# Two group attentions joined into one pipeline of sixteen tiles, with the weights replaced in place

**Profiler page.** The page is one execution under the profiler, slowest core; times in us unless marked ns, Lnnn a source line. Parts: engine busy times, 40 slices in busy tenths (PEclk is TensorE's granted clock), DMA queues, the critical chain, the costliest instruction groups (busy, mean ns, idle before and its releaser), DMA issues. The chain is left out here.

```text
span 2335.3 us, 54471 instructions
## 1 busy us (share of the span) xinstructions
PE 2087.2 (89%) x22556; PEld 1723.9 (74%) x22556; DVE 1442.4 (62%) x3140; ACT 1042.8 (45%) x2044; POOL 510.9 (22%) x530
## 2 busy tenths in 40 slices
PE   6999999999999999698886489999859999948884
PEld 4777777777777776577775389999758999947763
DVE  6666666666666665388898555554434554526885
ACT  3656566666666655144444234243223342413442
POOL 1000000000000000134443223343312334324642
PEclk9999999999999999899998789999879999979996
DMA  7001021010101010221200210000021000021000
GB/s 250 15 10 50 16 90 44 17 46 17 44 17 46 10 38 21 104 66 38 66 19 9 106 49 12 20 12 12 11 100 52 30 16 29 12 75 52 10 10 19
DMA packets 59990, 97.16 MB, mean 42 GB/s; under 512 B 7720, under 2 KB 50480, under 8 KB 57392
## 3 DMA queue, kind: packets, MB, share of 16 engines
q1 hardware_dynamic: 53760, 71.98, 9.5%
q10 hardware_dynamic: 5984, 21.69, 2.4%
HBM read 70.45 MB, written 23.20 MB: 40 GB/s over the span
## 5 line engine op out<-in xcount | busy, mean ns | idle before, releaser
L734 DVE CUSTOM_DVE_ANT_0 a_sm<-psum,a_strip 128x1024 f32<-128x1024 f32 x256 | 311.8, 1218 | 33.0 <-PE psum L577 33.0
L662 ACT ACTIVATE a_sm<-a_sm,a_mn 128x1024 f32<-128x1024 f32 x256 | 293.4, 1146 | 29.5 <-DVE a_mn L734 29.3
L667 ACT ACTIVATE a_pT<-psum 128x512 f32<-128x512 f32 x256 | 152.9, 597 | 302.5 <-PE psum L590 302.5
L590 PEld LDWEIGHTS psum<-ident,a_sm 128*128 128x128 f32 x2048 | 219.8, 141 | 83.6 <-issue 57.5
L590 PE MATMUL psum<-ident,a_sm 128*128 128x128 f32 x2048 | 280.0, 280 | 1.1 <-ACT a_pT L667 1.0
L741 DVE COPY a_pT<-psum 128x512 f32<-128x512 f32 x256 | 176.4, 689 | 131.7 <-PE psum L590 131.7
L605 PE MATMUL psum<-a_pT,a_V 128*64 128x256 f32 x2048 | 249.0, 385 | 1.3 <-DVE a_o L752 1.3
L1143 POOL TENSOR_TENSOR b_x_in<-b_x_in,b_bo_a 128x512 f32<-128x512 f32 x8 | 10.2, 1280 | 911.3 <-POOLq L528 911.3
L605 PEld LDWEIGHTS psum<-a_pT,a_V 128*64 128x64 f32 x2048 | 135.7, 136 | 77.8 <-issue 22.1
L577 PE MATMUL psum<-a_KH,a_QH 64*128 64x512 f32 x512 | 114.6, 443 | 2.5 <-DVE a_mn L734 2.5
L1138 POOL TENSOR_TENSOR b_act_lo<-b_act,b_act_hi 128x512 fp32r<-128x512 f32 x64 | 81.8, 1278 | 123.0 <-ACT b_act_hi L1069 123.0
(11 more groups left out here) (378 smaller groups left out, 4517.2 us busy)
## 6 DMA issues: line engine op xcount, KB each, us to landing
a_strip<-table SPq DMA_DIRECT2D x16, 960.0 KB, 6.5
oT<-a_o SPq DMA_DIRECT2D x64, 128.0 KB, 1.9
b_oT_in<-oT SPq DMA_DIRECT2D x8, 1024.0 KB, 5.5
a_raw<-in_a_wqkv SPq DMA_DIRECT2D x7, 384.0 KB, 3.4
s_x<-in_x_rev SPq DMA_DIRECT2D x4, 512.0 KB, 7.6
vb<-s_zero SPq DMA_DIRECT2D x8, 256.0 KB, 3.1
b_x_in<-in_x SPq DMA_DIRECT2D x8, 256.0 KB, 5.6
b_vb_in<-vb SPq DMA_DIRECT2D x8, 256.0 KB, 5.5
```

Of the source, the lines that this page charges most:

```text
L590: last = pe.transpose(psum[:, 4 + j, k * P:(k + 1) * P], sm[:, st % RING, kt * P:(kt + 1) * P], ident[:, :])
L662: a.activation(sm[:, st % RING, :], sm[:, st % RING, :], ACT.Exp, scale=-1.0, bias=mn[:, at:at + 1], accum_out=rsum[:, at:at + 1]).then_in ...
L667: a.activation(probs(st, 0), psum[:, 4, :].rearrange("p (k q) -> p k q", k=4), ACT.Copy).then_inc(sig("pT_act"), 1)
L734: v.tensor_tensor_reduce(out=sm[:, st % RING, :], in0=scores_banks(hl).rearrange("p c n -> p (c n)"), in1=strip[:, pair % 2, hl, qt * P:qt ...
```

**Timings so far.**

- median of 3 runs: 2337.27 us (2335.36 to 2342.68)
- profiled execution, its time: 2337.13 us
- profiled execution, its span: 2335.3 us
- busy over the span: PE, DVE, ACT, POOL: 89%, 62%, 45%, 22%
- first attention, 1423 to 1464 us: PE, DVE, ACT, POOL busy: 41.00, 22.48, 14.64, 15.47 of 41 us, granted clock 1.00
- end of the first attention, 1669 to 1710 us: PE 22.89 of 41 us, granted clock 0.81
- start of the second, 1710 to 1760 us: PE 35.72 of 50 us, granted clock 0.78
- second attention, 1840 to 1880 us: PE 40.00 of 40 us, granted clock 1.00

**Task.**

```python
def _mha(x, wqs, wks, wvs, pw, pb, g, b):
    q, k, v = (einsum('mld,hdk->mhlk', x, w) for w in (wqs, wks, wvs))   # 16 heads of 64
    attn = softmax(einsum('mhqk,mhsk->mhqs', q, k) / sqrt(64), axis=-1)
    out = einsum('mhqs,mhsv->mhqv', attn, v) - v
    out = out.transpose(0, 2, 1, 3).reshape(m, l, h * dv) @ pw + pb
    return _layernorm(out + x, g, b)

def _ffn(x, w1, b1, w2, b2, g, b):                                       # 256 -> 1024 -> 256
    return _layernorm(relu(x @ w1 + b1) @ w2 + b2 + x, g, b)

b, l, d = enc_input.shape
nl = 32
x = enc_input.reshape(-1, nl, d)                                         # enc_input is layernorm(x3)
x = _ffn(_mha(x, la_...), lf_...)
x = x.reshape(b, l // nl, nl, d).transpose(0, 2, 1, 3).reshape(-1, l // nl, d)
x = _ffn(_mha(x, sa_...), pf_...)
out = x.reshape(b, nl, l // nl, d).transpose(0, 2, 1, 3).reshape(b, l, d)  # the caller adds x3
```

**Modification.** One function, `group_attentions`, runs both attentions as one pipeline of 16 tiles (17 steps) in one block: tiles 0 to 7 are the first attention, tiles 8 to 15 the second. Each weight has a tile that holds its high and low part, and its whole value is loaded into the place of the low part. The first attention's six matrices are loaded at the start. Once the last product of tile 7 with a matrix is done, SyncE loads the second attention's matrix to the same place, and ScalarE and VectorE split it in steps 7 to 9. The bias and norm vectors of both are loaded at the start. A tile of the second attention is loaded once the first one's four tiles of the same batch are stored.

```diff
-def group_attention(nc, A, S, K, psum, ph, normed_first, old):
+def group_attentions(nc, A, S, K, psum, old):
...
-    src = S["x3"] if normed_first else S["a2p"]
+    NG = 2 * NP
+
+    def local(s):
+        return s < NP
+
+    def phase(s):
+        return s // NP
+
     with ExitStack() as ctx:
-        sig, have = Signals(nc, ph), Signals(nc, f"{ph}w")
+        sig, have = Signals(nc, "g"), Signals(nc, "gw")
 
         def sb(name, shape, dt=F32):
-            return ctx.enter_context(nc.sbuf_tensor(f"{ph}_{name}", shape, dt))
-
-
-        wqkv = sb("wqkv", [P, 3, 2, KC, H0 * DH], F32R)
-        pw, w1, w2 = sb("pw", [P, 2, HP, D], F32R), sb("w1", [P, 2, KC, FF], F32R), sb("w2", [P, 2, FF // P, D], F32R)
-        b1 = sb("b1", [P, FF // P])
-        vec = sb("vec", [P, 6, D])
+            return ctx.enter_context(nc.sbuf_tensor(f"g_{name}", shape, dt))
+
+
+        def weight(name, pieces, width):
+            both = sb(name, [P, 2, pieces, width], F32R)
+            size = pieces * width * 4
+            return both, nc.alloc_sbuf_tensor_at(f"g_{name}_raw", [P, pieces, width], F32, offset=nc.sbuf_base - size)
+
+        split = [(name, *weight(name, pieces, width))
+                 for name, pieces, width in (("wq", KC, H0 * DH), ("wk", KC, H0 * DH), ("wv", KC, H0 * DH),
+                                             ("pw", HP, D), ("w1", KC, FF), ("w2", FF // P, D))]
+        wq, wk, wv, pw, w1, w2 = (both for _, both, _ in split)
+        b1 = sb("b1", [P, 2, FF // P])
+        vec = sb("vec", [P, 2, 6, D])
         FH = FF // P
-        STORES = 16 * (P // SEG if normed_first else 1)
+
+        def stores(s):
+            return 16 * (P // SEG * min(s, NP) + max(s - NP, 0))
...
-        split = [("wq", wqkv[:, 0, :, :, :], qT), ("wk", wqkv[:, 1, :, :, :], kT), ("wv", wqkv[:, 2, :, :, :], val),
-                 ("pw", pw, late), ("w1", w1, late), ("w2", w2, late)]
-
-        def whole(both, buffer):
-            return buffer[:, :, :].rearrange("p a n -> p (a n)").rearrange("p (k n) -> p k n", k=both.shape[2])
+        names = [name for name, _, _ in split]
+        WQ, WK_, WV, PW, W1, W2 = range(len(split))
+
+        def whole(i):
+
+            return split[i][2][:, :, :]
+
+        def ready(s, i):
+            return len(split) * phase(s) + i + 1
...
-        for s in range(NP + 1):
-            front, back = s < NP, s > 0
+        for s in range(NG + 1):
+            front, back = s < NG, s > 0
...
         def rows_in(s):
-            return first[:, s % 2, :, :], src[s * CP:(s + 1) * CP, :].rearrange("(t p) d -> p t d", p=P)
+            dst, src = (x, S["x3"]) if local(s) else (e, S["a2p"])
+            at = s % NP * CP
+            return dst[:, s % 2, :, :], src[at:at + CP, :].rearrange("(t p) d -> p t d", p=P)
 
         def loaded(eng, s):
             if s < 2:
                 eng.wait_ge(have(f"rows{s}"), 16)
+            elif local(s):
+                eng.wait_ge(sig(f"ld_x{s % 2}"), 16 * (s // 2))
             else:
-                eng.wait_ge(sig(f"ld_x{s % 2}"), 16 * (s // 2))
-
-        weights = ([(n, whole(both, buffer), A[f"{ph}_{n}"]) for n, both, buffer in split[:4]]
-                   + [("vec", vec[:, :, :], A[f"{ph}_vec"]), ("b1", b1[:, :], A[f"{ph}_b1"])])
+                eng.wait_ge(sig(f"ld_e{s % 2}"), 16 * ((s - NP) // 2 + 1))
+
+        weights = [(names[i], whole(i), A[f"la_{names[i]}"]) for i in range(4)]
+        for ph, name in enumerate(("la", "sa")):
+            weights += [("vec", vec[:, ph, :, :], A[f"{name}_vec"]), ("b1", b1[:, ph, :], A[f"{name}_b1"])]
+        weights += [(names[i], whole(i), A[f"la_{names[i]}"]) for i in range(4, len(split))]
         with nc.Block() as block:
             @block.sync
             def _(sp):
                 def fetch(s):
-                    if normed_first:
+                    if local(s):
                         sp.wait_ge(sig("dl_h"), PT * (s - 1))
                     else:
                         sp.wait_ge(sig("e_pb"), s - 1)
                         sp.wait_ge(sig("dT_ps"), s - 1)
+                        sp.wait_ge(sig("st"), stores(((s - NP) // BP + 1) * BP))
                     dst, rows = rows_in(s)
-                    sp.dma_start(dst, rows).then_inc(sig(f"ld_x{s % 2}"), 16)
+                    sp.dma_start(dst, rows).then_inc(sig(f"ld_{'x' if local(s) else 'e'}{s % 2}"), 16)
 
                 def fetch_residual(s):
-                    r = s % 2
-                    if s >= 2:
+                    r, at = s % 2, s % NP * CP
+                    if s < NP + 2:
+                        sp.wait_ge(sig("dl_h"), PT * (s - 1))
+                    else:
                         sp.wait_ge(sig("result"), s - 1)
-                    sp.dma_start(x[:, r, :, :], S["x3p"][s * CP:(s + 1) * CP, :].rearrange("(t p) d -> p t d", p=P)
+                    sp.dma_start(x[:, r, :, :], S["x3p"][at:at + CP, :].rearrange("(t p) d -> p t d", p=P)
                                  ).then_inc(sig(f"ld_res{r}"), 16)
 
+                def replace(i, last, count):
+
+                    sp.wait_ge(sig(last), count)
+                    sp.dma_start(whole(i), A[f"sa_{names[i]}"]).then_inc(have(names[i]), 16)
+
                 def store(s):
+                    at = s % NP * CP
                     sp.wait_ge(sig("result"), s + 1)
-                    if normed_first:
+                    if local(s):
                         grid = S["a2p"].rearrange("(b i s t l) d -> b s l i t d", b=B, i=SEG, s=BP, t=PT)
                         for l in range(P // SEG):
                             sp.dma_start(grid[s // BP, s % BP, l, :, :, :],
                                          w[l * SEG:(l + 1) * SEG, :, :]).then_inc(sig("st"), 16)
                     else:
-                        sp.dma_start(S["x4p"][s * CP:(s + 1) * CP, :].rearrange("(t p) d -> p t d", p=P),
+                        sp.dma_start(S["x4p"][at:at + CP, :].rearrange("(t p) d -> p t d", p=P),
                                      w[:, :, :]).then_inc(sig("st"), 16)
 
                 for s in range(2):
                     load_rows(sp, have, s, [rows_in(s)])
-                for i, (name, both, buffer) in enumerate(split[4:]):
-                    sp.wait_ge(sig("w_lo"), 4 + i)
-                    sp.dma_start(whole(both, buffer), A[f"{ph}_{name}"]).then_inc(have(name), 16)
-                if not normed_first:
-                    fetch_residual(0)
-                    fetch_residual(1)
-                for s in range(NP):
-                    if s + 2 < NP:
+                for s in range(NG):
+                    if s + 2 < NG:
                         fetch(s + 2)
+                        if not local(s + 2):
+                            fetch_residual(s + 2)
+                    if s == NP - 2:
+                        replace(WQ, "dq_ps", 4 * NP)
+                        replace(WK_, "dk_ps", 4 * NP)
+                        replace(WV, "dv_ps", 4 * NP)
+                    if s == NP - 1:
+                        replace(PW, "dy_ps", NP)
+                        replace(W1, "f1_ps", 4 * NP)
+                        replace(W2, "fy_ps", NP)
                     store(s)
-                    if not normed_first and s + 2 < NP:
-                        fetch_residual(s + 2)
-                sp.wait_ge(sig("st"), STORES * NP)
+                sp.wait_ge(sig("st"), stores(NG))
...
                 def queries(s, half):
                     pe.wait_ge(sig("dT_out"), s + 1)
-                    pe.wait_ge(sig("w_lo"), 1)
-                    split_projected(pe, sig, banks, "dq", s, wqkv[:, 0, :, :, :], eT, HP, (2 * half, 2 * half + 1))
+                    pe.wait_ge(sig("w_lo"), ready(s, WQ))
+                    split_projected(pe, sig, banks, "dq", s, wq, eT, HP, (2 * half, 2 * half + 1))
...
-                def high_part(which):
-                    for name, both, buffer in which:
-                        a.wait_ge(have(name), 16)
-                        a.activation(both[:, 0, :, :], whole(both, buffer), ACT.Copy).then_inc(sig("w_hi"), 1)
+                def high_part(ph, i):
+                    a.wait_ge(have(names[i]), 16 * (ph + 1))
+                    a.activation(split[i][1][:, 0, :, :], whole(i), ACT.Copy).then_inc(sig("w_hi"), 1)
...
-                high_part(split[:1])
+                high_part(0, WQ)
                 columns(0)
-                high_part(split[1:3])
+                high_part(0, WK_)
+                high_part(0, WV)
                 queries(0, 0)
-                for s in range(NP + 1):
-                    front, back = s < NP, s > 0
+                for s in range(NG + 1):
+                    front, back = s < NG, s > 0
                     if front:
                         queries(s, 1)
+                        if s == NP - 1:
+                            high_part(1, WQ)
+                        if s == NP:
+                            high_part(1, WV)
+                        if s == NP + 1:
```

(82 more changed lines are left out.)

37 lines of the change are left out of this document (17 added, 20 removed).

**Effect.** Change in run time: -2.4%.

The changed kernel takes 2284.28 us (median of 4 runs, 2281.17 to 2285.06), the kernel before, timed beside it, 2339.32 us (2335.36 to 2342.68). The ratio is 0.9763, with a 95% interval of 0.9743 to 0.9783: 55 us faster. The forecast was 2282 us.

What follows compares the result with a forecast made beforehand. TensorE was taken to bound the middle of the first attention (40.9 us a step), but not the seam. Savings of 47.4 + 4.6 + 4.6 less 2 for replacements gave 54.6 us, so 2282 us, range 2273 to 2294.

Steps and rivals of the forecast that it cites:

- first full step of each attention: First full step of both attentions: without the wait for w2's buffer, 4.6 us go in the second, about 4.6 in the first.
- The term of the seam: Between the pw products of tile 7 and the second attention's tile 0: 88.3 us become one 40.9 us step, saving 47.4.
- The term of 2 us for the replacements: Six added weight loads and their splits on ScalarE and VectorE, placed in idle time: 2 us allowed as cost.
- The wait that the prediction named: ScalarE waits for wq, loaded behind tile 5's store, ahead of the value copies: the tightest replacement, within the 2 us allowed.
- The strongest way to be wrong: Each replacement holds up TensorE for load and split: 67 us lost against 56.6 saved, about 2348 us; chance of slower 0.02.

**Why the prediction was right, and which steps of it missed.**

**The main cause.** A step is the stretch from one tile's product with pw to the next tile's, 40.9 us where nothing disturbs it, and the seam is that stretch from the first attention's last tile to the second one's first. The kernel became 55 us faster (2339.3 to 2284.3 us) because the last tile of the first attention no longer drains alone while the first tile of the second one waits to be loaded and fills alone. From the product with pw for the first attention's last tile but one to that for the second attention's first tile passed 127.6 us before and pass 87.3 us now: 40.3 us. Another 9.8 us come from the first full step of each attention.

**What of the seam paid.** The prediction took the 88.3 us between the two products as drain, wait for rows and fill, all replaced by one step. Kernels that put back parts of it, or leave out parts of the change, show the shares of the 127.6 us:

| seam | last step and seam, us | whole kernel against before |
|---|---|---|
| two blocks, weights loaded early | 127.3 | 0.9942 (0.9926 to 0.9959) |
| one block, rows of the next attention loaded after the last store | 125.6 | 0.9937 (0.9920 to 0.9954) |
| one block, rows, transposes and first queries ahead, but drain before fill | 106.1 | 0.9841 (0.9819 to 0.9863) |
| the change | 87.3 | 0.9763 (0.9743 to 0.9783) |
| the change without replacement of the weights | 81.7 | 0.9741 (0.9726 to 0.9755) |
| the change with the six replacement loads into a spare buffer, no splits | 88.9 | 0.9767 (0.9738 to 0.9796) |
| the change with the splits in place, no replacement loads | 81.7 | 0.9750 (0.9730 to 0.9769) |

Doing away with the end of the block and having the weights there early is worth 1.7 to 2 us net (4.4 us at the seam itself, less what the early loads cost in the step before it), since the rows of the second attention came no sooner than the weights: TensorE still stood 12.3 us for them (16.5 us in the kernel before). Loading tile 8's rows ahead, as only the tiles of its own half of the batch have to be stored, and doing its first products ahead is worth 19.5 us (125.6 to 106.1). Running drain and fill against each other is worth the last 18.8 us (106.1 to 87.3). These shares are good to 2 or 3 us: each of the three kernels with replacement loads loses something else to them before the seam or in it.

**The first full steps.** The prediction gave 4.6 us to each, for w2 that waited for the buffer of w1. Measured: 46.1 to 40.9 us in the first attention and 45.5 to 40.8 us in the second, 9.8 us for 9.2. With only the early weights, in two blocks, both steps took 41.0 and 40.9 us, so the reason given was the right one and not the filling of the pipeline.

**Where the sum was off.** It came to 54.6 us, and the runs gave 55.0 (53.5 between the two profiled executions), but two of its terms missed, and gains outside of it made up for them. That the total came out within half a microsecond is luck; that the seam and the first full steps pay is not.

- The term of the seam, 47.4 us, set one ordinary step of 40.9 us in the place of 88.3 us. It left out that the step before the seam grows: before, that step had no next tile, and took 39.4 us; now it does tile 8's transposes and queries too, and would take 40.8 us undisturbed. That is 1.4 us less than said.
- The term of 2 us for the replacements was put on the splits and on the wait of ScalarE for wq, and was too small. The splits by themselves cost nothing: with them alone, in place, the two steps took 81.7 us. The six loads of 1 MB cost 5.6 us in the profile of the change (3.9 us in the step before the seam and 1.7 in the seam), and 7.2 us in a kernel with the loads alone. There they hit TensorE, which neither issues them nor waits for them. The wait that the prediction named did not reach TensorE in the change, but it is real: in the kernel with drain before fill the load of wq took 8.3 us instead of 5.3, ScalarE came to its other copies late, and TensorE waited 2.37 us.
- In the profiles 3.4 us were gained outside of the sum, before the first product with pw (1.4), in steps 2 to 6 (0.9) and behind the attentions (2.6, against 1.5 lost in the second one's later steps). The change doesn't explain them, and what sets them stays open; the first product with pw comes at 1377.6 to 1384.7 us in kernels whose work ahead of it is nearly the same.

The strongest way to be wrong, that each replacement stands in TensorE's way for its load and split (67 us), did not come: the kernels with and without them differ by 5.6 us at these steps.

**What the loads do.** The transfers of the changed kernel while wv is replaced, by queue, in 5.1 us; the digits are the busy tenths of its 16 DMA engines:

```profile
DMA  0000000990033006396969919699396905000000
...
q1 hardware_dynamic: 144, 1.05, 63.4%
q8 instruction: 1, 0.02, 1.2%
...
g_wv_raw<-in_sa_wv SPq DMA_DIRECT2D x1, 1024.0 KB, 4.8
```

The load is in flight from 1641.8 to 1646.6 us, and TensorE stops at 1646.0 us, after 17 of the 48 products of f1, until 1648.3 us. In the kernel with loads alone, where the load runs at the same place of the step but into another buffer, it stops after the same 17 products, and at the load of w1 both kernels stop after 47 products of the outputs. In the kernels without loads (neither loads nor splits, or splits alone) TensorE does not stop in these two steps. That the loads are the cause is so shown.

How they do it can be read from the one packet of the queue "instruction" (q8 above, 0.02 MB). Counted from the product with pw that starts the step before the seam, this packet moved at 20.1 and 20.4 us in the two kernels without loads, and at 22.8 to 22.9 us in the four kernels with them, when the load of wv was at its end. In three of these four TensorE ran on 2.3 to 2.4 us after it; in the fourth, with drain before fill, it was waiting for VectorE at that time and lost nothing by it. Other stops end the same way: in the change 2.2 us after the packet of 1698.8 us, in the kernel with loads alone 2.4 us after that of 1704.5 us. In the seam, the packet of 1698.8 us moved 30.9 us after the product with pw in the change and the one at the same place 28.0 us after it in the kernel without replacements. So a load held up an instruction packet by 2.5 to 3 us. That it carried TensorE's instructions is inferred, as no row says whose they are. The Trainium skill says in "Runtime: NRT & Kernel Launch", section "Instruction fetch mechanics", that the sequencer fetches instructions through a DMA queue in blocks, and that crossing into a block is "mostly hidden". The breaks at fixed instructions agree with blocks; if these stops are such crossings, up to 2.3 us of one were not hidden beside a 1 MB load.

The loads are not the only cause of such gaps. The kernel before has one of 1.59 us near the end of the step before the seam, 2.2 us after an instruction packet at 1658.9 us that had the DMA engines to itself, and the kernel with loads alone has one of 0.91 us in the seam, between two loads and 2.7 us after a packet at 1691.0 us. Nor does each load cost something: in the change those of wq, wk, pw and w2 went by without a stop.

After the stop in f1 the clock adds to the loss: the 31 other products took 5.34 us where 48 take 5.90, so about 1.5 us more than their share (an estimate from these two), and the granted clock of that step was 0.96 instead of 1.00. The two stops, 3.8 us, and this make up nearly all of the 5.6 us.

**What to carry to other kernels.**

Two pipelined stages that follow each other can be joined where the first tiles of the second need only early tiles of the first: the gain is the drain and the fill, and the wait for the first rows; the end of the block was a small part of it (4.4 us at the seam, of 88.3). Read it between the same product on either side of the seam, and start one step ahead, since the step before the seam takes over work of it. Where weights are swapped in flight by large loads, look for gaps of the busiest engine named "issue" while they are under way or just ended, and for the instruction packets before these gaps. Price the loads by whole steps with and without them, since they can also cost by a split that waits for a late one.

**What was not expected of the hardware.**

- Loads of 1 MB, issued by SyncE for other engines, stopped TensorE for up to 2.3 us at a time: the six cost 5.6 us in the change and 7.2 us in the kernel with the loads alone, the splits on VectorE and ScalarE without loads none.
- An instruction packet moved 2.5 to 3 us later beside such a load, and in the stops named above TensorE ran on 2.2 to 2.7 us after an instruction packet.
- The gaps come at fixed instructions, but not in every kernel with loads. The change and the kernel with loads alone stop after 17 products of f1 in the step before the seam. The kernel that loads the second attention's rows after the last store, and has no transposes of tile 8 ahead of that f1, stops after 22, and the one with drain before fill does not stop there.
- Another gap comes in the third step of the second attention in every kernel (0.81 us before, 1.55 in the change, 1.71 without replacements, 1.37 with splits alone), with no load under way in the change; what sets that one stays open.
